# Final layer norm: per-group statistics in PSUM, another order of the Newton step, and shifts by POOL

**Profiler page.** The page is one execution under the profiler, slowest core; times in us unless marked ns, Lnnn a source line. Parts: engine busy times, 40 slices in busy tenths (PEclk is TensorE's granted clock), DMA queues, the critical chain, the costliest instruction groups (busy, mean ns, idle before and its releaser), DMA issues.

```text
span 338.5 us, 7218 instructions
## 1 busy us (share of the span) xinstructions
PE 270.1 (80%) x1618; PEld 203.7 (60%) x1618; DVE 256.2 (76%) x1037; ACT 202.0 (60%) x533; POOL 178.3 (53%) x173
## 2 busy tenths in 40 slices
PE   4999958989997889697749989899999999980000
PEld 1555636668785557576636957688788888860000
DVE  0558659998777999999964668987677777760994
ACT  2567765567676586867546475456556656550276
POOL 0497870000044657065727447777777777773820
PEclk9999999999999999999965899999999999996555
DMA  7950000000001711011115441133445421114925
GB/s 204 371 159 2 0 1 1 2 0 3 0 26 42 280 36 56 8 35 33 51 47 128 115 101 42 51 96 77 124 119 129 120 69 48 47 46 121 384 86 155
DMA packets 26077, 28.87 MB, mean 85 GB/s; under 512 B 5029, under 2 KB 20647, under 8 KB 25652
## 3 DMA queue, kind: packets, MB, share of 16 engines
q1 hardware_dynamic: 20196, 17.28, 17.7%
q0 software_dynamic: 4848, 10.60, 9.6%
q10 hardware_dynamic: 992, 0.53, 0.7%
HBM read 17.27 MB, written 11.58 MB: 85 GB/s over the span
## 4 chain that ended last, share of the span: by engine, by line
PE 43%; DVE 22%; issue 13%; POOL 9%; ACT 6%; DMA 4%; SPq 1%; DVEq 0%; ACTq 0%; POOLq 0%
PE PS L548 9%; PE PS L528 6%; POOL spare L1322 6%; PE PS L530 5%; PE PS L529 5%; PE PS L537 4%; PE PS L455 3%; POOL spare L1326 3%; PE PS L518 3%; DVE pr L899 2%; DVE pr L892 2%; DMA wup<-in_muT 2%; DVE st L1262 2%; PE PS L442 1%; PE PS L359 1%
## 5 line engine op out<-in xcount | busy, mean ns | idle before, releaser
L1349 POOL DMA_INDIRECT buckets<-rows,posi x64 | 64.5, 1008 | 91.2 <-DVE posi L1025 73.5
L1362 POOL DMA_INDIRECT expert_out<-sil,xg x39 | 38.3, 983 | 19.9 <-DVE sil L1150 9.7
L1131 DVE TENSOR_TENSOR hh<-PS,sg 128x256 f32<-128x256 f32 x71 | 30.1, 424 | 24.3 <-ACT sg L748 23.1
L748 ACT ACTIVATE sg<-PS 128x256 f32<-128x256 f32 x71 | 27.3, 385 | 35.4 <-PE PS L530 33.9
L548 PE MATMUL PS<-wdn,hT 128*128 x284 | 44.7, 280 | 0.7 <-DVE sil L1150 0.6
L455 PE MATMUL PS<-vp,pT 128*128 128x128 f32 x288 | 39.2, 282 | 4.3 <-DVE xres L911 3.7
L430 PE MATMUL PS<-kT,qT 128*128 128x512 f32 (+3 forms) x96 | 36.8, 493 | 3.5 <-ACT kT L639 2.7
L455 PEld LDWEIGHTS PS<-vp,pT 128*128 128x128 f32 x288 | 35.2, 194 | 6.3 <-issue 5.0
L548 PEld LDWEIGHTS PS<-wdn,hT 128*128 128x128 f32 x284 | 37.7, 193 | 1.7 <-issue 1.3
L1362 POOL DMA_INDIRECT expert_out<-pr,ex x32 | 31.5, 984 | 9.8 <-issue 7.3
L678 ACT ACTIVATE ex<-PS,nbias 128x128 f32<-128x128 f32 (+7 forms) x32 | 23.7, 740 | 21.6 <-DVE nbias L893 21.4
(11 more groups left out here) (180 smaller groups left out, 630.9 us busy)
## 6 DMA issues: line engine op xcount, KB each, us to landing
xg<-buckets SPq DMA_DIRECT2D x39, 65.5 KB, 2.1
ex<-buckets SPq DMA_DIRECT2D x32, 65.5 KB, 2.1
xres<-in_mu POOLq DMA_DIRECT2D x1, 2048.0 KB, 12.4
wup<-in_wupT SPq DMA_DIRECT2D x1, 2048.0 KB, 8.7
qT<-expert_out SPq DMA_DIRECT2D x8, 256.0 KB, 5.0
kT<-expert_out SPq DMA_DIRECT2D x8, 256.0 KB, 5.2
out<-kT SPq DMA_DIRECT2D x8, 256.0 KB, 2.3
wup<-in_muT SPq DMA_DIRECT2D x1, 1024.0 KB, 9.5
```

What stands on the lines that cost most here:

```text
L748: ac(sg[:, j % 2, :], PS[:, 1 + j % 2, HIDDEN:2 * HIDDEN], ACT.Silu).then_inc(S_si, 1)
L1131: tt(hh[:, j % 2, :], PS[:, 1 + j % 2, 0:HIDDEN], sg[:, j % 2, :], ALU.mult).then_inc(S_h, 1)
L1349: gp.indirect_dma_start(buckets, bass.IndirectOffsetOnAxis(ap=posi[:, g % SLOTS, k, t:t + 1], axis=0), rows[:, g % SLOTS, t, k, :], None). ...
L1362: gp.indirect_dma_start(ydram, bass.IndirectOffsetOnAxis(ap=row_of(j)[:, D:D + 1].bitcast(I32), axis=0), out_of(j), None, bounds_check=PAI ...
```

**Starting point.**

| | before |
|---|---|
| median of 3 runs | 340.21 us |
| the profiled execution's own time | 340.4 us |
| its span in the profile | 338.5 us |
| DVE busy | 256.2 us (76%) |
| ACT busy | 202.0 us (60%) |
| POOL busy | 178.3 us (53%) |
| first addition on POOL starts | 311.96 us |
| last addition on POOL ends | 323.65 us |
| last shift on ACT ends | 335.79 us |
| each store of a group, issue to landing | 2.3 us median |

**Computes.**

```python
def _layernorm(x, axis=-1, eps=1e-05):
    m = jnp.mean(x, axis=axis, keepdims=True)
    v = jnp.var(x, axis=axis, keepdims=True)
    return (x - m) / jnp.sqrt(v + eps)
...
    x = L0_attn_mu
    x = _layernorm(x + _L0_attn_ref(x, ...), axis=-1)
    x = _layernorm(x + _L0_ffn_ref(x, ...), axis=-1)
    return x
```

**Patch.** Means and variances (`mv2`) and the first roots (`r02`) move from SBUF to PSUM, into banks that TensorE no longer uses. The Newton step computes rs = r (1.5 - 0.5 v r r) as ((-0.5 v) r) r rather than (-0.5 (r r)) v, with one operand in PSUM in each operation. DVE's tile of the even groups goes. From group 3 on, POOL shifts the first tile of the group after its additions, and ACT the other three; in the last group DVE shifts one and ACT two. ACT shifts all four tiles of the first three groups.

```diff
@@ -159,11 +159,14 @@
             return 16 * (j // RING + 1)
 
         ya = qT; yb = kT
-        st2 = sb("st2", [P, 2, G, 6]); mv2 = sb("mv2", [P, 2, G, 2])
-        vv2 = sb("vv2", [P, 2, G]); ln2 = sb("ln2", [P, 2, G]); r02 = sb("r02", [P, 2, G])
+        st2 = sb("st2", [P, 2, G, 6]); vv2 = sb("vv2", [P, 2, G]); ln2 = sb("ln2", [P, 2, G])
         rq2 = sb("rq2", [P, 2, G]); rh2 = sb("rh2", [P, 2, G]); rs2 = sb("rs2", [P, 2, G]); nm2 = sb("nm2", [P, 2, G])
 
         PS = ctx.enter_context(nc.psum_tensor("PS", [P, 8, 512], F32))
+
+        r02 = PS[:, 2:4, 0:G]
+        mv2 = PS[:, 6, 0:2 * G * 2].rearrange("p (s t k) -> p s t k", t=G, k=2)
+        POOLED = 3
 
         def score(slot, w):
             return PS[:, 2 * slot:2 * slot + 2, :].rearrange("p a n -> p (a n)")[:, 0:w]
@@ -202,7 +205,7 @@
         S_f1 = sem("choices_added")
         S_vv = sem("variance_biased"); S_n1 = sem("rstd_squared"); S_n2 = sem("rstd_error_made"); S_n3 = sem("rstd_refined")
         S_m4 = sem("final_shift_made")
-        S_f7 = sem("final_normed"); S_f8 = sem("final_first_normed"); S_out = sem("out_stored"); S_passed = sem("waits_passed")
+        S_f7 = sem("final_normed"); S_f8 = sem("final_first_normed"); S_f9 = sem("final_second_normed"); S_out = sem("out_stored"); S_passed = sem("waits_passed")
 
         block = ctx.enter_context(nc.Block())
         WLOADS, CLOADS = 5, 8
@@ -318,7 +321,10 @@
             out = io["out"].rearrange("(g t p) n -> g p t n", t=G, p=P)
             for g in range(NG):
                 sp.wait_ge(S_f7, g + 1)
-                sp.wait_ge(S_f8, g // 2 + 1)
+                if g >= POOLED:
+                    sp.wait_ge(S_f8, g - POOLED + 1)
+                if g == NG - 1:
+                    sp.wait_ge(S_f9, 1)
                 sp.dma_start(out[g], yb[:, g * CH:(g + 1) * CH].rearrange("p (t n) -> p t n", n=D)).then_inc(S_out, 16)
             sp.wait_ge(S_out, 16 * NG)
 
@@ -805,7 +811,7 @@
             nc.scalar.preload_act_table_set("natural_log_exp_and_others")
             def final_norm(g):
                 act.wait_ge(S_m4, g + 1)
-                for t in range(1 - g % 2, G):
+                for t in range(0 if g < POOLED else 1 if g < NG - 1 else 2, G):
                     at = slice((g * G + t) * D, (g * G + t + 1) * D)
                     last = ac(yb[:, at], ya[:, at], ACT.Identity, bias=nm2[:, g % 2, t:t + 1], scale=rs2[:, g % 2, t:t + 1])
                 last.then_inc(S_f7, 1)
@@ -1274,23 +1280,26 @@
 
             def final_newton1(g):
                 dve.wait_ge(S_rs, NG + g + 1)
-                tt(rq2[:, g % 2, :], r02[:, g % 2, :], r02[:, g % 2, :], ALU.mult).then_inc(S_n1, 1)
+                stt(rq2[:, g % 2, :], vv2[:, g % 2, :], -0.5, r02[:, g % 2, :], ALU.mult, ALU.mult).then_inc(S_n1, 1)
 
             def final_newton2(g):
                 dve.wait_ge(S_n1, NG + g + 1)
-                stt(rh2[:, g % 2, :], rq2[:, g % 2, :], -0.5, vv2[:, g % 2, :], ALU.mult, ALU.mult).then_inc(S_n2, 1)
+                tt(rh2[:, g % 2, :], rq2[:, g % 2, :], r02[:, g % 2, :], ALU.mult).then_inc(S_n2, 1)
 
             def final_newton3(g):
                 dve.wait_ge(S_n2, NG + g + 1)
+                if g - 2 >= POOLED:
+                    dve.wait_ge(S_f8, g - 2 - POOLED + 1)
                 stt(rs2[:, g % 2, :], rh2[:, g % 2, :], 1.5, r02[:, g % 2, :], ALU.add, ALU.mult).then_inc(S_n3, 1)
 
             def final_shift(g):
                 dve.wait_ge(S_n3, NG + g + 1)
                 stt(nm2[:, g % 2, :], mv2[:, g % 2, :, 0], -1.0, rs2[:, g % 2, :], ALU.mult, ALU.mult).then_inc(S_m4, 1)
 
-                if g % 2 == 0:
-                    at = slice(g * G * D, (g * G + 1) * D)
-                    ts(yb[:, at], ya[:, at], mv2[:, g % 2, 0, 0:1], rs2[:, g % 2, 0:1], ALU.subtract, ALU.mult).then_inc(S_f8, 1)
+                if g == NG - 1:
+                    dve.wait_ge(S_m4, NG)
+                    at = slice((g * G + 1) * D, (g * G + 2) * D)
+                    ts(yb[:, at], ya[:, at], rs2[:, g % 2, 1:2], nm2[:, g % 2, 1:2], ALU.mult, ALU.add).then_inc(S_f9, 1)
 
             for g in range(NG + 1):
                 if g < NG:
@@ -1374,6 +1383,11 @@
                 pool.wait_ge(S_ya[g], 32)
                 gp.tensor_tensor(ya[:, g * CH:(g + 1) * CH], ya[:, g * CH:(g + 1) * CH], yb[:, g * CH:(g + 1) * CH], ALU.add).then_inc(S_f1, 1)
 
+            for g in range(POOLED, NG):
+                pool.wait_ge(S_m4, g + 1)
+                at = slice(g * G * D, (g * G + 1) * D)
+                gp.tensor_scalar(yb[:, at], ya[:, at], rs2[:, g % 2, 0:1], nm2[:, g % 2, 0:1], ALU.mult, ALU.add).then_inc(S_f8, 1)
+
 
 def kernel(**inputs):
     import ml_dtypes
```

**Predicted.** With DVE's stalls gone, ACT was taken to bound the final stage, ending near 330.7 us against 335.8, 5.1 us sooner. Less 0.3 for PSUM operands and hand-offs, 340.2 - 4.8 = 335.4 us, range 333.9 to 337.6.

**Outcome.** Faster: a run takes 0.61% less time than it did.

| | before | after |
|---|---|---|
| median of 15 runs | 340.12 us | 338.36 us |
| lowest to highest | 338.24 to 341.57 | 336.14 to 339.71 |
| the profiled execution's own time | 340.4 us | 338.29 us |
| its span in the profile | 338.5 us | 336.5 us |
| first addition on POOL starts | 311.96 us | 311.12 us |

The medians differ by 1.8 us. The ratio of the two kernels is put at 0.9939, with a 95% interval of [0.9919, 0.9958]: faster by 2.1 us (1.4 to 2.8), where 4.8 were forecast and 338.36 us lies above the range. Within the profiled executions the final stage, from POOL's first addition to the end of the span, went from 338.5 - 311.96 = 26.5 us to 336.5 - 311.12 = 25.4 us. The other 0.8 us of the difference between the two spans passed before that stage, whose instructions the diff leaves as they are; the executions of one kernel scatter by over 3 us.

The account below looks back on a forecast made before the run.

Parts of the forecast that it names:

- DVE's stalls under POOL's additions go with a PSUM operand: Final stage: small DVE operations, slow with all operands in SBUF, lose nearly all their stalls, together about 5 us.
- the sum of the stalls: DVE in the final stage: 2.0, 1.1, 0.9 and 1.0 us over four kinds of operation, together about 5 us.
- Shifts on ACT end 5.1 us sooner: End of the final stage: ACT, at 2.1 then 1.7 us a group, runs to about 330.7, against 335.8.
- the first shift: Start of ACT's shifts in the final stage, put near 317.1 us.
- PSUM operands and hand-offs cost extra, 0.3 us taken back: Final stage: 0.3 us subtracted from the 5.1 us gain for dearer PSUM operands and hand-offs.
- POOL's tile, 0.3 to 0.5 us, fits beside ACT's: Final stage: POOL's tile, a quarter of a 1.26 us addition, runs beside ACT's tiles.
- The other side, stalls of DVE under POOL's new tiles, about 342 us: Last five groups: DVE stalls whenever POOL computes, 1.1 us each, less tiles saved; chance of slower 0.03.
- a slower kernel: Whole kernel: the outcome slower than before, given chance 0.03, against 0.94 for faster and 0.03 for within 0.3%.

**Why the prediction was right about the way and wrong about the time.**

The main cause of the measured outcome: the change freed 5.7 us in the final stage and then gave 4.6 of them back, because it put computations on POOL behind its additions, the last of them in the last group. At the end of the program POOL drains for 7.8 to 7.9 us after it has nothing left to do, and in all eight profiles the execution ended 0.3 us or more behind that. In the changed kernel the stores are done 20.4 us after the stage's first addition and POOL's drain is over at 25.1; the stage ends at 25.4, for 26.5 before. With POOL's five tiles given to ACT, and nothing else undone, the stores are done later (21.5) and the stage ends at 21.9; that kernel took 336.29 us. With POOL made to wait for the last shift in the kernel before, and no computation added, the stage went from 26.5 to 31.7 us.

Point by point:

- **DVE's stalls under POOL's additions go with a PSUM operand: right.** It was read from small operations of 1.1 us that cost 0.13 us elsewhere. After the change the longest of the eight second Newton operations is 157 ns, for 1145 before. The reason that the prediction gave needs a correction. It called slow the operations with all their operands in SBUF and set the row statistics apart by their one tensor source. But the operation on the variances has one tensor source as well, and it took up to 766 ns before; the sum of the stalls left it out, (241 - 161) x 8 = 0.6 us. The move to PSUM alone made the kernel 336.53 us (ratio 0.9907) and the stage 3.6 us shorter. The Trainium skill's page "SBUF — State Buffer", section "Who interferes with whom", states that a DVE instruction with two SBUF inputs contends with a GpSimd instruction that reads SBUF, and one with at most one such input, outside the 2-port modes, doesn't. The traces agree for the small operations: 128 to 1145 ns with both inputs in SBUF, 150 to 157 with one. An operation with one SBUF tensor can stall too, as the traces show: the shift of one tile, from SBUF to SBUF, ranged from 342 to 1008 ns with the means and first roots in PSUM. Whether it ran in a 2-port mode no trace shows.
- **Shifts on ACT end 5.1 us sooner: the right kind, somewhat too small.** Counted from the first addition the forecast had ACT ending at 18.7 us; it ended at 17.8, for 23.8 before. It had added durations that overlap: a group of four tiles with its logarithm and root takes 1.87 us from start to start, not 2.1, and one of three 1.48, not 1.7. Against that, the first shift came 5.8 us after the first addition and not 5.1.
- **PSUM operands and hand-offs cost extra, 0.3 us taken back: true of DVE, but not where it counts.** The aggregation of the row statistics rose from 155 to 165 ns, 0.3 us over 32 of them. The median of the second Newton operation rose from 130 to 152 ns, and that of the third fell from 156 to 148. But ACT sets the pace, and its root, written to PSUM, fell from 205 to 177 ns.
- **POOL's tile, 0.3 to 0.5 us, fits beside ACT's: this is the step that failed.** The tile took 0.45 to 0.52 us and did end before ACT's last. The price was not the tile but where POOL's last instruction ended: 17.3 us after the first addition, for 11.7 before. The drain behind it took 7.8 us, where the sum had 0. Without that term the end would have been the stores', 20.8 us after the first addition, or 5.7 us less than before; with it the gain is 1.1 us in the profile, and 2.1 (1.4 to 2.8) over all runs.
- **The other side, stalls of DVE under POOL's new tiles, about 342 us: didn't happen.** With POOL's tiles running in the last five groups, no DVE operation of 128x4 took over 163 ns. But a slower kernel was nearer than the forecast gave it: the new split of the tiles without the move to PSUM took 344.52 us, ratio 1.010. There the stores are done 2 us sooner than before, and the drain ends the stage 2.7 us later.

A warning could have been read beforehand. The profile of before showed POOL's drain at the end of the block, 9152 ns from 322.4, so over at 331.6, and the stores done at 338.1. Those 6.5 us were the slack. How long the drain takes behind a later instruction wasn't known then, but the forecast used the slack up from both sides: it made the last shift 5.1 us earlier and put a tile on POOL beside it, near 330 us. An estimate from the 7.9 us between POOL's last addition and the end of its drain then has the drain over near 338, which leaves next to no gain. The prediction treated the stores' chain as the only one that could set the end.

Two things stay open. What POOL's drain does in its 7.8 us, and whether it depends on this kernel's use of POOL for scatters into DRAM, wasn't tried. And the difference of the medians between the change with and without POOL's tiles is 2.1 us, with ratios in [0.9919, 0.9958] and [0.983, 0.994], which overlap, where the stage shows 3.5 us; the cause rests on the profiles and on the two runs with something late on POOL.

**What to carry to other kernels.**

Before work is moved to an engine that is otherwise finished, look at what its closing costs: the end of a kernel is the latest of all the engines' own ends, and one of them may have a long tail that was hidden. Read it as slack: the engine's last instruction plus its drain, against the last store. Give such an engine only work that ends before the last store by more than its drain. No run here tried that: with POOL's tile of the last group alone taken away, its drain still ended 3.5 us behind the stores. And where one engine's operations stretch while another computes, moving small operands to the other memory can be a cheap cure, worth testing by itself before anything is added to it.

**What the runs showed of the hardware.**

- POOL's drain at the end of the program took 7.8 to 7.9 us from the moment that POOL had reached it and had finished its last instruction, in all eight profiles; even behind a bare wait (7831 ns). SP's took 7 ns, TensorE's 607 to 608 ns.
- A bare wait on POOL for another engine's last work, with no instruction behind it, made the stage 5.2 us longer (31.7 for 26.5).
- DVE operations of 128x4 with inputs in SBUF alone took up to 1273 ns beside POOL's additions (1265 in the kernel before), and in no run over 164 ns with a PSUM operand. POOL's additions took 1.26 to 1.27 us each before and after the change, so nearly all of the price was DVE's.
- The waits of SP's queue put the hole at the end down to TensorE, which had drained by 303, over 28 us before that hole began at 331.5. Only the view of the closing line, engine by engine, showed POOL.
